# Two graph attention layers on one core: the first tile in quarters, x tile by tile, and the list check inside the last sum of layer 0

### What is the reference?

```python
# layer 0: keys are L0_gnn_ks (8192 x 128)
scores = leaky_relu(x @ ks.T, 0.2)
scores = where(adj > 0, scores, -9e15)
x = layernorm(x + softmax(scores, axis=1) @ ks)
# layer 1: Wh = (x @ W) as (N, 4 heads, 32)
e = leaky_relu(s_src[:, None, :] + s_dst[None, :, :], 0.2)   # Wh . a_src, Wh . a_dst
e = where(adj[:, :, None] > 0, e, -9e15)
h = einsum('ijh,jhd->ihd', softmax(e, axis=1), Wh)
x = layernorm(x + elu(h.reshape(N, 128)))
```

### Which lines change?

The adjacency rows of tile 0 are loaded in four quarters, and ScalarE's conversion and TensorE's packing of tile 0 go quarter by quarter. x is loaded in 64 tiles, each behind the adjacency rows of its tile, where one load of 4 MB stood between tiles 0 and 1. The two engines that use a tile of x wait for it. VectorE works out the spill map and spill indices of tile 0 before it sorts the codes of tile 1, where they came after. TensorE packs tile 2 ahead of its first full step. At the end of layer 0, the list check comes before the norm of the last tile, the last sum begins after the first seven weighed keys, and ScalarE copies the index lists of tiles 0 and 1 of layer 1 before it reads the flag. The check's scratch moves from `weighed` to the second adjacency buffer.

```diff
@@ -424,27 +428,44 @@  (SyncE)
+            def load_first():
+
+                for k in range(4):
+                    sp.dma_start(adj_sb[:, 0, k * QUARTER:(k + 1) * QUARTER],
+                                 adj[0:P, k * QUARTER:(k + 1) * QUARTER]).then_inc(first_in[k] if k < 3 else adj_in[0], 16)
+                sp.wait_ge(adj_in[0], 16)
+
...
-                sp.wait_ge(adj_in[b], half * 32 + 16)
+                sp.wait_ge(adj_in[b], half * 32 + (16 if b else 0))
...
+            def load_x(t, half, b):
+
+                if not isinstance(t, int) or t >= 2:
+                    sp.wait_ge(x_in[b], half * 16)
+                    sp.sem_inc(settled, 1)
+                sp.dma_start(x_sb[:, bass.ds(t, 1), :].rearrange("p a d -> p (a d)"),
+                             x[bass.ds(t * P, P), :]).then_inc(x_in[b], 16)
+
...
-            load_adj(0, 0, 0)
-            sp.dma_start(x_sb[:, :, :], x_v).then_inc(x_in, 16)
+            load_first()
             load_adj(1, 0, 1)
+            load_x(0, 0, 0)
+            load_x(1, 0, 1)
 
             def step(t, half, b):
                 sp.wait_ge(hit_ready, t - 1)
                 load_adj(t, half, b)
+                load_x(t, half, b)
@@ -537,11 +558,23 @@  (ScalarE)
+            def first_hits():
+
+                for k in range(4):
+                    if k < 3:
+                        act.wait_ge(first_in[k], 16)
+                    else:
+                        act.wait_ge(adj_in[0], 16)
+                    quarter = act.activation(hit[:, 0, k * QUARTER:(k + 1) * QUARTER],
+                                             adj_sb[:, 0, k * QUARTER:(k + 1) * QUARTER], ACT.Relu,
+                                             accum_out=first_sum[:, k:k + 1])
+                    quarter.then_inc(first_hit if k < 3 else hit_ready, 1)
...
-            hits(0, 0, 0)
+            first_hits()
@@ -635,13 +668,20 @@  (ScalarE, after the last keep_wh)
+            act.wait_ge(idx_kept, TILES)
+            for b in range(2):
+                act.wait_ge(late_gathered[b], 16 * (PRIMARY - EARLY) * (TILES // 2))
+                act.wait_ge(early_gathered[b], 16 * EARLY * (TILES // 2))
+                act.wait_ge(spill_gathered[b], 16 * BLOCKS * (TILES // 2))
+                copy_idx(b, 0, b)
+
             with act.If(sparse(act) == 0):
...
                     if maps:
-                        copy_idx(t, half, b)
                         if not isinstance(t, int) or t >= 2:
+                            copy_idx(t, half, b)
@@ -868,6 +903,8 @@  (VectorE)
             def early_gathers(t, half, b):
 
                 dve.wait_ge(early_gathered[b], half * (16 * EARLY) + 16 * EARLY)
+                dve.sem_inc(settled, 1)
+                dve.wait_ge(x_in[b], half * 16 + 16)
                 dve.sem_inc(settled, 1)
@@ -988,9 +1025,16 @@
-            step(0, 0, 0, attend=False, end=False)
             restart_chain()
-            dve.wait_ge(x_in, 16)
+            lists(0, 0, 0)
+            spill_map(0, 0, 0)
+            spill_idx(0, 0, 0, lambda s: None)
+            link(nc.vector.memset(step_end[:, :], 0.0))
+            restart_chain()
+            sort_codes(1, 0, 1)
+            split_codes()
...
             step(1, 0, 1, end=False)
@@ -999,11 +1043,11 @@
             step(TILES, TILES // 2, 0, lst=False)
-            step(TILES + 1, TILES // 2, 1, lst=False, attend=False)
...
             restart_chain()
+            spill_prob(TILES - 1, TILES // 2 - 1, 1)
+            dve.wait_ge(hit_ready, TILES)
+            link(nc.vector.tensor_reduce(edge_sum[:, 0:1], first_sum[:, :], AX, ALU.add))
             link(nc.vector.tensor_scalar(bad[:, 0, :], neg_all[:, :, 0], -1.0, None, ALU.is_lt))
...
                         dve.sem_inc(S[name], 1)
+            norm_a(TILES - 1, TILES // 2 - 1, 1)
+            norm_b(TILES - 1, TILES // 2 - 1, 1)
             dve.wait_ge(bad_summed, 1)
@@ -1140,14 +1186,31 @@  (TensorE)
+            def first_pack():
+
+                for k in range(FOLD):
+                    if k < FOLD - 2:
+                        pe.wait_ge(first_hit, k // 2 + 1)
+                    else:
+                        pe.wait_ge(hit_ready, 1)
+                    for c in range(2):
+                        lo = k * POS + c * 512
+                        mm(ps_code[c][:, :], scaled_id[:, k, :], hit[:, 0, lo:lo + 512], start=(k == 0), stop=False)
+                for c in range(2):
+                    last = positions(c)
+                last.then_inc(packed, 1)
@@ -1216,6 +1280,20 @@
+            def last_sum(b):
+
+                pe.wait_ge(var_ready, TILES - 1)
+                pe.wait_ge(part_weighed, TILES)
+                for s in range(PART):
+                    mm(ps_y[:, 0:D], ident[:, :], weighed[:, s, 0:D], start=(s == 0), stop=False)
+                pe.wait_ge(weighted, TILES)
+                for s in range(PART, PRIMARY):
+                    mm(ps_y[:, 0:D], ident[:, :], weighed[:, s, 0:D], start=False, stop=False)
...
@@ -1247,10 +1325,11 @@
-            pack(0, 0, 0, (0, 1))
+            first_pack()
+            ends(0, 0, 0)
+            maps(0, 0, 0)
             pack(1, 0, 1, (0, 1))
-            pe.wait_ge(x_in, 16)
-            step(0, 0, 0, attend=False, end=False)
+            pack(2, 1, 0, (0, 1))
             step(1, 0, 1, end=False)
@@ -1260,10 +1339,10 @@
             step(TILES, TILES // 2, 0, lst=False)
-            step(TILES + 1, TILES // 2, 1, lst=False, attend=False)
-
+            last_sum(1)
             pe.wait_ge(bad_ready, 1)
             mm(ps_end[0:1, 0:1], bad_n[:, :], ones[:, 0:1], start=True, stop=True).then_inc(bad_summed, 1)
+            finish(TILES - 1, TILES // 2 - 1, 1)
```

More of the change, by code:

```diff
@@ L63, in adj_resnorm_kernel @@
     GROUPS = N // 512
-    x_v = x.rearrange("(t p) d -> p t d", p=P)
+    QUARTER = N // 4
     with ExitStack() as ctx:
@@ L137, in adj_resnorm_kernel @@
         edge_sum = sb("edge_sum", [P, TILES])
+        first_sum = sb("first_sum", [P, 4])
         pos_high = sb("pos_high", [P, POS // 256], BF16)
@@ L152, in adj_resnorm_kernel @@
         wa = weighed[:, 2, :].rearrange("p (h k) -> p h k", h=H)
-        bad = weighed[:, 0:2, :].rearrange("p a (g t) -> p (a g) t", t=TILES)
         bad_n = sb("bad_n", [P, 1])
@@ L162, in adj_resnorm_kernel @@
         key_row = adj_sb[:, 1, :].bitcast(F32)
+        bad = key_row[:, 0:4 * TILES].rearrange("p (k t) -> p k t", t=TILES)
         blocks = weighed[:, 0:4, :]
@@ L176, in adj_resnorm_kernel @@
         ps_prob = ps_xs[:, 0:2 * H * SLOTS].rearrange("p (b h s) -> p b h s", b=2, h=H)
-        x_in, w_in, iotas, consts, w_ready = (sem(n) for n in ("x_in", "w_in", "iotas", "consts", "w_ready"))
+        w_in, iotas, consts, w_ready = (sem(n) for n in ("w_in", "iotas", "consts", "w_ready"))
+        x_in = [sem("x_in0"), sem("x_in1")]
         adj_in = [sem("adj_in0"), sem("adj_in1")]
+        first_in = [sem("first_in0"), sem("first_in1"), sem("first_in2")]
+        first_hit = sem("first_hit")
         early_gathered = [sem("early_gathered0"), sem("early_gathered1")]
@@ L539, in hits @@
             def hits(t, half, b):
-                act.wait_ge(adj_in[b], half * 32 + 32)
+                act.wait_ge(adj_in[b], half * 32 + (32 if b else 16))
                 if not isinstance(t, int) or t >= 2:
@@ L636, in _, with copy_idx @@
             keep_wh(TILES - 1, TILES // 2 - 1, 1)
-            with act.If(sparse(act) == 0):
[L640 to L644, removed]
+            def copy_idx(t, half, b):
+                if not isinstance(t, int) or t >= 2:
+                    act.wait_ge(gathered2[b], half * (16 * GATHERS))
+                act.activation(idx[:, b, :], idx_all[:, bass.ds(t, 1), :].rearrange("p a n -> p (a n)"),
+                               ACT.Copy).then_inc(T["idx_copied"], 1)
+            act.wait_ge(idx_kept, TILES)
[4 more added lines that the diff above has]
+                copy_idx(b, 0, b)
+            with act.If(sparse(act) == 0):
                 def copy_ends(t, half, b):
@@ L676, in step2 @@
                         finish2(t - 2, half - 1, b)
[L678 to L682, removed]
                 step2(0, 0, 0, attend=False, end=False)
@@ L1142, in pack, with positions @@
                         mm(ps_code[c][:, :], scaled_id[:, k, :], hit[:, b, lo:lo + 512], start=(k == 0), stop=False)
[L1143 to L1148, removed]
+                    last = positions(c)
                 if 1 in halves:
                     last.then_inc(packed, 1)
+            def first_pack():
[8 more added lines that the diff above has]
+                for c in range(2):
+                    last = positions(c)
+                last.then_inc(packed, 1)
+            def positions(c):
+                mm(ps_code[c][:, :], scaled_id[:, FOLD, :],
+                   pos_high[:, 2 * c:2 * c + 2].rearrange("p (n a) -> p n a", a=1).to_broadcast([P, 2, 256]),
+                   start=False, stop=False)
```

(10 more changed lines are left out.)

### What does the profiler show before the change?

One profiled execution on the slowest core, in us unless ns is written; L12 is line 12 of the kernel. 1 busy time (PEld: TensorE's weight loads), 2 busy tenths in 40 slices (PEclk: granted clock), 3 DMA queues, 4 the chain that ended last, 5 costly groups with the idle time before them and its releaser, 6 DMA issues.

```text
span 3009.3 us, 37913 instructions
## 1 busy us (share of the span) xinstructions
PE 1636.3 (54%) x9026; PEld 1389.3 (46%) x9026; DVE 1741.3 (58%) x9832; ACT 1064.1 (35%) x2433; POOL 2194.1 (73%) x2313
## 2 busy tenths in 40 slices
PE   2666666766766776766624444444444444444444
PEld 1555555555555555555523343343343343343343
DVE  3877777777777777777624434434434434444443
ACT  3666666666666666666311000000000100100100
POOL 2777777777777777777747777777777777777774
PEclk8787887887787787887756666666666666666666
DMA  8676666666676676675212222222222222222221
GB/s 320 237 260 231 235 257 233 232 258 234 231 259 235 231 258 236 231 261 205 53 34 57 57 57 57 57 57 57 57 56 57 57 56 56 57 57 57 57 56 40
DMA packets 113031, 435.65 MB, mean 145 GB/s; under 512 B 41008, under 2 KB 57648, under 8 KB 96560
## 3 DMA queue, kind: packets, MB, share of 16 engines
q1 hardware_dynamic: 39216, 281.36, 24.0%
q0 software_dynamic: 73728, 153.50, 21.6%
HBM read 426.18 MB, written 8.52 MB: 144 GB/s over the span
## 4 chain that ended last, share of the span: by engine, by line
POOL 43%; issue 19%; DVE 14%; DMA 12%; PE 10%; ACT 1%; POOLq 0%; DVEq 0%; SPq 0%; ACTq 0%
POOL keys L525 28%; POOL keys L497 13%; DMA keys<-in_L_gnn_ks_dram,idx 9%; PE ps_y L1214 5%; DVE prod L881 3%; POOL keys L504 3%; DMA keys<-wh_rows,idx 2%; DVE cols L756 1%; DMA adj_sb<-in_adj_dram 1%; DVE found L758 1%; PE ps_score L1168 1%; DVE cand L748 1%; DVE keys L1058 1%; PE ps_spill L1182 1%; PE ps_xs L1194 1%
## 5 line engine op out<-in xcount | busy, mean ns | idle before, releaser
L525 POOL DMA_INDIRECT keys<-wh_rows,idx x1152 | 1098.2, 953 | 385.4 <-issue 344.1
L497 POOL DMA_INDIRECT keys<-in_L_gnn_ks_dram,idx x960 | 912.9, 951 | 336.7 <-issue 283.2
L1214 PE MATMUL ps_y<-keys,ident 128*128 128x128 f32 x1920 | 372.8, 382 | 343.2 <-DVE keys L1075 343.2
L1214 PEld LDWEIGHTS ps_y<-keys,ident 128*128 128x128 f32 x1920 | 360.7, 294 | 359.0 <-DVE keys L1075 186.4
L543 ACT ACTIVATE hit<-adj_sb 128x8192 bf16<-128x8192 int32 x64 | 449.5, 7023 | 44.7 <-DMA adj_sb<-in_adj_dram 44.7
L1033 DVE TENSOR_TENSOR spread<-slot_hot,keys 128x100 f32<-128x100 f32 x192 | 39.2, 259 | 622.3 <-DMA keys<-wh_rows,idx 622.3
L1168 PE MATMUL ps_score<-spread,to_row 128*128 128x25 f32 (+1 forms) x768 | 148.9, 343 | 373.0 <-DVE spread L1033 345.5
L1214 PEld LDWEIGHTS ps_y<-weighed,ident 128*128 128x128 f32 x1920 | 321.8, 265 | 8.6 <-ACT weighed L601 8.6
L1214 PE MATMUL ps_y<-weighed,ident 128*128 128x128 f32 x1920 | 321.2, 346 | 8.0 <-ACT weighed L601 8.0
L1168 PEld LDWEIGHTS ps_score<-spread,to_row 128*128 128x128 f32 x768 | 127.1, 245 | 418.7 <-DVE spread L1033 360.8
L596 ACT ACTIVATE weighed<-keys,prob 128x128 f32<-128x128 f32 x960 | 293.2, 392 | 3.5
(11 more groups left out here) (140 smaller groups left out, 3035.3 us busy)
## 6 DMA issues: line engine op xcount, KB each, us to landing
adj_sb<-in_adj_dram SPq DMA_DIRECT2D x128, 2048.0 KB
keys<-in_L_gnn_ks_dram,idx POOLq DMA_INDIRECT x1152, 2.6
keys<-wh_rows,idx POOLq DMA_INDIRECT x1152
wh_rows<-wh_sb SPq DMA_DIRECT2D x64, 66.0 KB
out_dram<-x SPq DMA_DIRECT2D x64, 64.0 KB, 1.6
weighed<-in_L_gnn_a_dram SPq DMA_DIRECT2D x1, 128.0 KB, 4.8
w_ext<-in_L_gnn_W_dram SPq DMA_DIRECT2D x1, 64.0 KB, 2.0
x_sb<-in_x_dram SPq DMA_DIRECT2D x1, 0.5 KB, 21.3
```

What stands on the lines that cost most here:

```text
L497: pool.indirect_dma_start(out=keys[:, b, s, 0:D], out_offset=None, in_=ks, in_offset=bass.IndirectOffsetOnAxis(ap=idx[:, b, s:s + 1], axis ...
L525: pool.indirect_dma_start(out=keys[:, b, s, :], out_offset=None, in_=wh_dram, in_offset=bass.IndirectOffsetOnAxis(ap=idx[:, b, s:s + 1], a ...
L1214: mm(ps_y[:, 0:D], ident[:, :], rows[:, s, 0:D], start=(s == 0), stop=False)
```

### How fast was the old version?

| what | before |
|---|---|
| time, median of 3 runs | 3010.82 us (3010.03 to 3011.12) |
| the profiled execution's own time | 3011.52 us |
| its span | 3009.3 us |
| GpSimd busy | 2194.1 us, 73% |
| VectorE busy | 1741.3 us, 58% |
| TensorE busy (matmul) | 1636.3 us, 54% |
| ScalarE busy | 1064.1 us, 35% |
| DMA, mean over the span | 145 GB/s |
| chain that ended last | GpSimd 43%, issue 19%, VectorE 14%, DMA 12%, TensorE 10% |

### What did the forecast say?

GpSimd's gathers were taken to set layer 0's pace, with time to win only where it waits: 3010.8 less 15.5 at the start and 9.5 between the layers, plus one for stalls, gives 2987 us, range 2981 to 2993.

### Faster or slower?

Run time went down by 0.93%.

The changed kernel took 2980.94 us (median of 4 runs, 2979.32 to 2982.75), the kernel before 3010.57 us beside it (3010.03 to 3011.12). The ratio is 0.9907, 95% interval 0.9895 to 0.9919: 29.6 us less.

The account below looks back on a forecast made before the run.

Parts of the forecast that it names:

- between the layers: Layer 0 to layer 1: list check fits VectorE's idle time, last row store then releases the gathers; 9.5 us earlier.
- x holds tile 1: Start: tile 1's adjacency rows wait behind 4 MB of x; without it they land at 34.5, 10.7 us earlier.
- a queue that runs empty: Start: tile 1 is issued only when tile 0 has landed, which takes 3.8 us off the landing gain.
- the quarters are off the path: Start: quarters bring tile 0 forward about 10 us, but mostly end its gathers sooner, at about 55.5.
- the earlier spill map: Start, landing to gather of tile 1: tile 0's spill map and indices, some 4.8 of 30.9 us, are done earlier.
- The sum of the start: Start: earlier landing plus earlier spill map put tile 1's first gather at about 60.6, 15.5 us earlier.
- one for stalls: Start: 1 us added to the time for stalls of tiles 2 and 3, whose lists have less lead.
- The early start of the last sum: End of layer 0: gains under 2 us, since the list check ends at about 1517.3.
- The feared cost of the wait for x on every tile: Layer 0: x loads delay VectorE's first dots, GpSimd loses 0.5 us a tile, 31 us, giving 3017; slower had chance 0.02.

### Why was the prediction right in direction and came out 6 us too high?

The change made the kernel 29.6 us faster, 3010.57 to 2980.94. The forecast was 2987 us, a gain of 24 us, with a range of 2981 to 2993; the measured time lies at its low end (0.06 us below it). Of the 6 us between forecast and result, 2.1 lie at the start (16.6 gained where 14.5 were forecast), 1.1 between the layers (10.6 against 9.5), 0.5 in the rest of layer 0, and 2.4 in layer 1, where no work was changed.

**The main cause.** GpSimd's gathers set the pace of layer 0 (22.5 us for a tile's 18), and the gain is idle time of GpSimd at two places. At the start it is 16.6 us, read at the first gather of tile 2: GpSimd begins 10.0 us earlier (33.88 instead of 43.92) and then stands still for 3.1 us instead of 9.6. This needs two things together: x out of the way of tile 1, and tile 0 begun early. With x tile by tile alone on the kernel before, tile 2's gather came 8.6 us earlier; with x in one load again in the changed kernel, 0.3 us earlier, since GpSimd began at 33.81 but then stood still for 19 us; with tile 0 converted whole in the changed kernel, 10.9 us; with everything, 16.6. Between the layers it is 10.6 us in the two traces: VectorE's check of the lists, which stood behind the last sum of layer 0, now runs while that sum is made, and the store of the last rows lets the gathers of layer 1 begin. With the new end alone that gap was 9.0 us shorter in its trace, and the kernel's time 10.6 us (interval 6 to 15).

**That x holds tile 1, and taking it out brings its landing forward** was right: the first half of tile 1 took 7.30 us instead of 25.30. The landing itself was put at 34.5, 10.7 us earlier, and came at 31.55, 13.6 earlier. The forecast was two halves (14.5 us) less 3.8 for a queue that runs empty. Both were about right: with only x loaded tile by tile, tile 1 landed 14.6 us earlier, and waiting for all of tile 0 before tile 1 is issued made tile 1 land 15.4 us after tile 0 where it had been 12.2. The term that was left out is the quarters: they brought the landing of tile 0 from 18.62 to 16.11, and tile 1, issued behind it, moved with it.

**That the quarters are off the path was wrong.** The forecast reasoned that tile 0's gathers would end at 55.5, before tile 1's list at 60.6 (they ended at 56.20, and tile 1 began at 58.09). But that 55.5 already held the quarters. With tile 0 converted whole, its gathers began at 42.25 instead of 33.88, ran without a wait, and made tile 1's start at 64.98 instead of 58.09 and tile 2's 5.7 us later; the kernel was 23.3 us faster than before instead of 29.6. The forecast's own numbers could have told it: tile 0 starting at 43.92, as before, ends 22.5 us later, at 66.4, after the 60.6 that it gave for tile 1. This did not spoil the sum, as the forecast was for the kernel with quarters, but it named the wrong parts as what the gain rests on. One of its readings may have hidden this: it took tile 0's gathers to be done about ten microseconds before tile 1's began in the kernel before. Only the 15 direct ones were (at 62.50); the three spill gathers ran from 69.95 to 73.39, and from there to 76.09 it is 2.7 us.

**That the earlier spill map is worth about 4.8 us** was right in mechanism: with the old order of VectorE and TensorE put back in the changed kernel, tile 1's gather came 4.3 us later, tile 2's 2.9 us later. With tile 0 converted whole it could bring nothing at tile 1, which then began right behind tile 0's last gather and not at its own list.

**The sum of the start** was 15.5 us less one for stalls, and 16.6 were measured: landing 3 us earlier than forecast, 0.4 us more from landing to gather (26.5 against 26.1), and 1.5 us of stall at tile 2 where one was allowed; tile 2 had none before.

**Between the layers** the forecast was 9.5 us. The check and its semaphore steps (9.8 us, from 1490.06 to 1499.88) went into VectorE's idle time before the last residual, as it said, and the store of the last rows took over from the flag as what releases the gathers of layer 1. The early start of the last sum was put at under 2 us, since the check ends last; it does, by 0.9 us, and the path from VectorE's reciprocal to the last residual shrank by 2.25 us against the kernel before (12.44 to 10.19) and by 2.6 against the kernel with the check moved but the sum not begun early (12.81). With the check moved and neither the early sum nor the early index copies, the path from the last residual to the first gather shrank from 14.43 to 5.97 us, which is the bulk. The index copies ahead of the flag brought nothing; the forecast gave them no term.

**The rest.** The start and the end make 27.2 us, and the last gather of layer 0 came a further 0.5 us earlier. The other 2.4 us of the profiled 30.0 stood in layer 1, where no work was changed; its length varied between 1446.4 and 1450.2 us over the eight kernels traced, all with the same layer 1. On one chip it was 1448.05 us with the old end of layer 0 and 1448.8 to 1450.2 with the new one. It is scatter, and no part of the mechanism; without those 2.4 us the time would be an estimated 2983 us, inside the range. The feared cost of the wait for x on every tile did not come: 22.59 us a tile before, 22.58 after.

### What carries over to other kernels?

A resource that works without pause is delayed only at its beginning, so look for what holds each of its first pieces of work, and then for what would hold it next: here the load ahead of tile 1, the start on tile 0 and VectorE's order each hide the others, and the parts are not additive (8.6 us for x alone, 0.3 for the quarters and the order with x still in one load, 16.6 together). To call a part "off the path", work out the schedule without it, not the one that has it. Large loads that nothing needs yet belong behind the small ones that start the pipeline, and checks that only feed a branch belong in the idle time before the last result, so that the store and not the branch ends last. One thing is left here and was not tried: tile 1 lands some 2 to 3 us later because its first half is issued only when tile 0 has landed, and GpSimd still stands still for 3.1 us before tiles 1 and 2.

### What did the runs show of the hardware that was not expected?

A burst of four 1 MB loads issued in 2 us moved 4 MB in 14.4 us (1.67 to 16.08). The pair of 2 MB loads in the kernel before, the second issued at 11.07 only after the first had landed, had ScalarE begin at 18.62 where the burst let it begin its last quarter at 16.11. The next tile's 4 MB landed 15.4 us behind the burst when its first half was issued only after the burst had landed, and 12.2 us behind tile 0 when its first half was issued right behind tile 0's second (with x loaded tile by tile and nothing else changed).

The store of the last rows of layer 0, 66 KB, took 1.58 to 3.01 us in the six traces in which it releases the gathers of layer 1. It is one reason why the gap between the layers varied from 23.7 to 25.6 us in the five kernels with the same end of layer 0.

The 44 semaphore steps that VectorE makes behind the check, without any arithmetic, take 4.0 to 4.4 us, 0.09 to 0.10 us each (1495.85 to 1499.88 after, 1526.66 to 1531.04 before). The page counts none of it as busy, and in the changed kernel they, not the sum, hold the last residual by 0.9 us.

The same kernel, the one before, took 3010.6, 3013.7 and 3009.1 us on three occasions, the last two on different chips, a spread of 4.6 us, larger than several terms of this sum. In the traces, layer 1 alone varied by 3.8 us with unchanged work. Terms of 2 to 4 us are therefore read from the starts of tiles 1 and 2 and from short paths between the layers, not from the kernel's time.
